# First loads, fc low parts, LayerNorm chains and wi/wo copies of a four-layer residual kernel rearranged

## What was changed

- The three index loads stand first on SyncE's queue, each with its own semaphore; tile 0's x is loaded by ScalarE's queue. `first_loads` issues the b0 and b1 rows ahead of w1.
- The folded bias leaves `w_fold` and becomes a stage of its own, `b_fold`, after l1a. fc1_0's transposes move ahead of l1a. The prologue's PSUM areas are written out by hand.
- The low parts of fc1_0 and fc1_1 are subtracted by VectorE instead of GpSimd; fc2_0's stays on GpSimd and waits there for tile 0's x2_tok.
- The chains of tiles 1, 2 and 3 are spread over more rounds, and low-rank sums, the turned wi/wo pieces and batch 1's weights get other rounds. The turned wi/wo pieces are copied from PSUM by ScalarE instead of VectorE.
- `KEEP_WARM` goes from 6 to 10 matmuls ahead of tile 0's ln_out.

```diff
-KEEP_WARM = 6, 0
+KEEP_WARM = 10, 0
...
-    plan = [("x_in", 0), ("b0", 0), ("w_diag", 0), ("x_in_lo", 0), ("w_fold", 0), ("w_plain", w0_), ("w_fold_lo", 0),
-            ("w_hi", w0_), ("w_lo", w0_), ("w_adapt", 0), ("l1a", 0), ("h1", 0), ("h1_lo", 0), ("l0", 0), ("x1_copy", 0), ("l1b", 0), ("s", 0),
-            ("bias", 0), ("w_plain", fc1_0), ("w_hi", fc1_0), ("stats", 0), ("w_lo", fc1_0), ("x_in", 1),
-            ("w_plain", fc2_0), ("w_hi", fc2_0), ("centre", 0), ("w_lo", fc2_0), ("x2_tok", 0), ("ln_out", 0), ("x2_hi", 0),
-            ("x2_lo", 0), ("x2", 0), ("x_in_lo", 1)]
+    plan = [("x_in", 0), ("w_diag", 0), ("x_in_lo", 0), ("w_fold", 0), ("w_plain", w0_), ("w_fold_lo", 0),
+            ("w_hi", w0_), ("w_lo", w0_), ("w_plain", fc1_0), ("b0", 0), ("l1a", 0), ("b_fold", 0), ("w_adapt", 0), ("h1", 0),
+            ("h1_lo", 0), ("l0", 0), ("w_hi", fc1_0), ("w_lo", fc1_0), ("x1_copy", 0), ("l1b", 0), ("s", 0),
+            ("bias", 0), ("x_in", 1), ("w_plain", fc2_0), ("stats", 0), ("w_hi", fc2_0), ("centre", 0), ("x2_tok", 0),
+            ("w_lo", fc2_0), ("ln_out", 0), ("x2_hi", 0), ("x2_lo", 0), ("x2", 0), ("x_in_lo", 1)]
...
-                         ("stats", 4), ("centre", 5), ("x2_tok", 5), ("ln_out", 6), ("x2_hi", 6), ("x2_lo", 7), ("x2", 7)):
+                         ("l1b", 4), ("s", 4), ("stats", 5), ("centre", 6), ("x2_tok", 7), ("ln_out", 8), ("x2_hi", 8),
+                         ("x2_lo", 9), ("x2", 9)):
...
-    for at, name in ((1, "l1a"), (1, "h1"), (1, "h1_lo"), (2, "l0"), (2, "x1_copy"), (2, "l1b"), (2, "s"), (3, "stats"), (3, "centre"), (4, "x2_tok"),
-                     (4, "ln_out"), (5, "x2_hi"), (5, "x2_lo"), (6, "x2")):
+    for at, name in ((1, "l1a"), (1, "h1"), (1, "h1_lo"), (2, "l0"), (2, "x1_copy"), (2, "l1b"), (3, "s"), (4, "stats"),
+                     (5, "centre"), (5, "x2_tok"), (6, "ln_out"), (6, "x2_hi"), (7, "x2_lo"), (7, "x2")):
         put(at, name, 1)
-    put(5, "lora_a", 0)
-    put(6, "w_turn", (0, "wi_0"))
-    put(7, "w_turn", (0, "wi_1"))
+    put(3, "lora_a", 0)
+    for at, piece in ((3, "wi_0"), (8, "wi_1"), (12, "wo_0"), (14, "wo_1")):
+        put(at, "w_turn", (0, piece))
...
-    put_front(2, 15)
-    put_front(3, 29)
+    put_front(2, 14)
+    put_front(3, 30)
     put(25, "lora_a", 1)
-    put(31, "lora_b_wi", 1)
-    put(33, "lora_b_wo", 1)
+    put(40, "lora_b_wi", 1)
+    put(41, "lora_b_wo", 1)
...
-BY_POOL = [(0, piece) for piece in ("fc1_0", "fc2_0", "fc1_1")]
+BY_POOL = [(0, "fc2_0")]
...
# first_loads: b0 and b1 rows ahead of w1
+            q.dma_start(b0_raw[0:K, b, :], as_rows(b0[bass.ds(subj, 1)])).then_inc(b0_loaded[b], 16)
+            for half in range(2):
+                q.dma_start(b0_raw[K:K + 1, b, half * A:(half + 1) * A], b1[bass.ds(lang, 1)]).then_inc(b0_loaded[b], 16)
             for half in range(2):
                 q.dma_start(w1_raw[:, :, half * A:(half + 1) * A],
                             w1[bass.ds(lang, 1)].rearrange("a (k p) n -> p (a k) n", p=P)).then_inc(fold_loaded[b], 16)
...
# SyncE
-            sp.dma_start(idx[0:1, 0:B], subj_idx.rearrange("(a b) -> a b", a=1)).then_inc(subj_loaded, 16)
-            load_x(0)
-            for n, source in ((1, lang_idx), (2, exp_idx)):
-                sp.dma_start(idx[0:1, n * B:(n + 1) * B], source.rearrange("(a b) -> a b", a=1)).then_inc(idx_loaded, 16)
+            for n, (source, done) in enumerate(((subj_idx, subj_loaded), (lang_idx, lang_loaded), (exp_idx, exp_loaded))):
+                sp.dma_start(idx[0:1, n * B:(n + 1) * B], source.rearrange("(a b) -> a b", a=1)).then_inc(done, 16)
...
# ScalarE
+            act.dma_start(x_tok[:, 0], x_rows[0:TOKENS, :].rearrange("(i p) d -> p i d", p=P)).then_inc(x_loaded[0], 16)
...
+                elif name == "w_turn":
+                    fn(raw[:, SLOT[arg]], source, ACT.Copy).then_inc(turned, 1)
...
# GpSimd, fc2_0's low part
                     pool.wait_ge(plain_copied, n + 1)
+
+                    pool.wait_ge(x2_tok_full, BLK)
                     hi, lo = plain_dest(arg[1])
```

More of the change, by code:

```diff
@@ L62, in put_front @@
     def put_front(tile, first):
-        for name, at in (("x_in", 0), ("x_in_lo", 1), ("l1a", 2), ("h1", 2), ("h1_lo", 3), ("l0", 3), ("x1_copy", 3), ("l1b", 4), ("s", 4),
-                         ("stats", 4), ("centre", 5), ("x2_tok", 5), ("ln_out", 6), ("x2_hi", 6), ("x2_lo", 7), ("x2", 7)):
+        for name, at in (("x_in", 0), ("x_in_lo", 1), ("l1a", 2), ("h1", 2), ("h1_lo", 3), ("l0", 3), ("x1_copy", 3),
+                         ("l1b", 4), ("s", 4), ("stats", 5), ("centre", 6), ("x2_tok", 7), ("ln_out", 8), ("x2_hi", 8),
+                         ("x2_lo", 9), ("x2", 9)):
             put(first + at, name, tile)
@@ L74, in make_plan @@
             put(at, name, piece)
-    for at, name in ((1, "l1a"), (1, "h1"), (1, "h1_lo"), (2, "l0"), (2, "x1_copy"), (2, "l1b"), (2, "s"), (3, "stats"), (3, "centre"), (4, "x2_tok"),
-                     (4, "ln_out"), (5, "x2_hi"), (5, "x2_lo"), (6, "x2")):
+    for at, name in ((1, "l1a"), (1, "h1"), (1, "h1_lo"), (2, "l0"), (2, "x1_copy"), (2, "l1b"), (3, "s"), (4, "stats"),
+                     (5, "centre"), (5, "x2_tok"), (6, "ln_out"), (6, "x2_hi"), (7, "x2_lo"), (7, "x2")):
         put(at, name, 1)
-    put(5, "lora_a", 0)
-    put(6, "w_turn", (0, "wi_0"))
-    put(7, "w_turn", (0, "wi_1"))
+    put(3, "lora_a", 0)
+    for at, piece in ((3, "wi_0"), (8, "wi_1"), (12, "wo_0"), (14, "wo_1")):
+        put(at, "w_turn", (0, piece))
     put(8, "lora_b_wi", 0)
     put(9, "lora_b_wo", 0)
+    put(7, "w_adapt", 1)
     put(9, "b0", 1)
     put(10, "bias", 1)
[L85 to L88, removed]
     put(10, "w_diag", 1)
@@ L91, in make_plan @@
     put(11, "w_fold_lo", 1)
-    for at, piece in ((13, "w0"), (18, "fc2_1")):
+    put(12, "b_fold", 1)
+    for at, piece in ((11, "wi_0"), (13, "wo_0"), (15, "wi_1"), (16, "wo_1")):
+        put_lora_sum(at, 0, piece)
+    for at, piece in ((12, "w0"), (24, "fc2_1")):
         put(at, "w_plain", (1, piece))
@@ L95, in make_plan @@
         put(at + 1, "w_lo", (1, piece))
-    put(7, "w_adapt", 1)
-    put_front(2, 15)
-    put_front(3, 29)
+    put_front(2, 14)
+    put_front(3, 30)
     put(25, "lora_a", 1)
-    put(31, "lora_b_wi", 1)
-    put(33, "lora_b_wo", 1)
+    put(40, "lora_b_wi", 1)
+    put(41, "lora_b_wo", 1)
     for n, piece in enumerate(("wi_0", "wi_1", "wo_0", "wo_1")):
-        put_lora_sum(41 + 2 * n, 1, piece)
+        put_lora_sum(43 + 2 * n, 1, piece)
     for ph, (layer, tile) in enumerate(PHASES):
@@ L123 @@
 PLAN = make_plan()
-PAIR_STAGES = ("b0", "bias", "x_in", "w_plain", "w_fold", "l0", "l1a", "l1b", "ln_out", "lora_b_wi", "lora_b_wo",
+PAIR_STAGES = ("b0", "bias", "x_in", "w_plain", "w_fold", "b_fold", "l0", "l1a", "l1b", "ln_out", "lora_b_wi", "lora_b_wo",
                "w_turn", "w_lora", "out")
@@ L134 @@
 FIRST_UP = PLAN.index(("up", 0))
-BY_POOL = [(0, piece) for piece in ("fc1_0", "fc2_0", "fc1_1")]
+BY_POOL = [(0, "fc2_0")]
+PROLOGUE_AREA = {("x_in", 0): 0, ("w_fold", 0): 2, ("w_plain", (0, "w0")): 3, ("w_plain", (0, "fc1_0")): 0, ("b0", 0): 1,
+                 ("l1a", 0): 2, ("b_fold", 0): 1, ("l0", 0): 3, ("l1b", 0): 1, ("bias", 0): 2, ("x_in", 1): 3,
+                 ("w_plain", (0, "fc2_0")): 2, ("ln_out", 0): 0}
 RELEASED_BY = {"x_in": "x_in_lo", "l1a": "h1", "l0": "x1_copy", "l1b": "s", "ln_out": "x2", "w_fold": "w_fold_lo"}
@@ L148, in make_areas @@
         at = PLAN.index(stage)
-        early = at < FIRST_UP and (name in ("w_plain", "b0", "bias", "w_fold") or stage == ("x_in", 1))
         if name == "w_plain":
@@ L155, in make_areas @@
             free = PLAN.index((RELEASED_BY.get(name, name), arg))
-        area = min((2, 3) if early else (0, 1), key=lambda a: last[a][1] if a in last else -1)
+        area = PROLOGUE_AREA[stage] if at < FIRST_UP else min((0, 1), key=lambda a: last[a][1])
         assert area not in last or last[area][1] < at, (stage, last[area])
@@ L259, in build @@
         subj_loaded = sem("subj_loaded")
-        idx_loaded = sem("idx_loaded")
+        lang_loaded, exp_loaded = sem("lang_loaded"), sem("exp_loaded")
         x_loaded = [sem(f"x_loaded{t}") for t in range(TILES)]
@@ L285, in build @@
         fold_hi, fold_lo = sem("fold_hi"), sem("fold_lo")
+        b1_folded = sem("b1_folded")
         rows_summed = sem("rows_summed")
@@ L414, in wait_released @@
             elif name == "w_fold":
-                pe.wait_ge(fold_hi, 2 * (arg + 1))
                 pe.wait_ge(fold_lo, arg + 1)
+            elif name == "b_fold":
+                pe.wait_ge(b1_folded, arg + 1)
             elif name == "w_plain":
@@ L450, in first_loads @@
                             w1[bass.ds(lang, 1)].rearrange("a (k p) n -> p (a k) n", p=P)).then_inc(fold_loaded[b], 16)
-            q.dma_start(b0_raw[0:K, b, :], as_rows(b0[bass.ds(subj, 1)])).then_inc(b0_loaded[b], 16)
-            for half in range(2):
```

(33 more changed lines are left out.)

## What the kernel has to compute

```
x = x + (x @ W0[subj].T + b0[subj])                               # layer 0, 256 -> 256
h = relu(x @ W1[lang] + b1[lang])                                 # layer 1, 256 -> 64
x = x + layernorm(x + h @ W2[lang] + b2[lang]) * gamma + beta
h = gelu(x @ fc1.T + fc1_b)                                       # layer 2, 256 -> 1024
x = x + concat(h @ fc2.T + fc2_b, h @ experts_w[exp].T + experts_b[exp])
h = relu(x @ wi.T + low-rank terms(common, subj))                 # layer 3, 256 -> 1024
x = x + (h @ wo.T + low-rank terms(common, subj))
```

## The kernel as it stood

| | before |
|---|---|
| median of 3 runs | 270.31 us (270.21 to 270.55) |
| the profiled execution's own time | 271.59 us |
| its span | 269.9 us |
| mean granted TensorE clock | 0.955 |
| TensorE (PE) busy | 242.1 us, 90% |
| VectorE (DVE) busy | 139.9 us, 52% |
| ScalarE (ACT) busy | 117.2 us, 43% |
| GpSimd (POOL) busy | 50.0 us, 19% |

### Profiler output for the unedited kernel

One profiled execution on the slowest core, in us unless ns is written; L12 is line 12 of the kernel. 1 busy time (PEld: TensorE's weight loads), 2 busy tenths in 40 slices (PEclk: granted clock), 3 DMA queues, 4 the chain that ended last, 5 costly groups with the idle time before them and its releaser, 6 DMA issues.

```text
span 269.9 us, 3220 instructions
## 1 busy us (share of the span) xinstructions
PE 242.1 (90%) x1154; PEld 199.2 (74%) x1154; DVE 139.9 (52%) x216; ACT 117.2 (43%) x184; POOL 50.0 (19%) x42
## 2 busy tenths in 40 slices
PE   7098379979979999998999999679999999999994
PEld 6088368858858888886888888468888888888882
DVE  2115942865576679659345626962273445225322
ACT  2126449328646366613364573324255633212211
POOL 3330901112700362301015000100004450000000
PEclk9759959999989999999999999979999999999999
DMA  5753512934120030000004000000004000001302
GB/s 166 226 160 78 151 32 94 213 68 68 44 53 2 1 78 2 0 0 0 2 0 78 1 2 0 0 1 0 2 11 67 2 0 0 0 0 28 53 0 78
DMA packets 30985, 11.89 MB, mean 44 GB/s; under 512 B 23910, under 2 KB 29882, under 8 KB 30970
## 3 DMA queue, kind: packets, MB, share of 16 engines
q1 hardware_dynamic: 30162, 11.55, 17.8%
q10 hardware_dynamic: 552, 0.13, 0.2%
q0 software_dynamic: 256, 0.01, 0.1%
HBM read 9.59 MB, written 2.10 MB: 43 GB/s over the span
## 4 chain that ended last, share of the span: by engine, by line
PE 76%; DVE 13%; ACT 3%; DMA 3%; issue 2%; ACTq 1%; SPq 0%
PE acc L631 10%; PE hid_ps L631 10%; PE acc L633 10%; PE acc L632 10%; PE hid_ps L633 10%; PE hid_ps L632 10%; PE pairs L636 4%; DVE x_tok L1090 4%; DVE stats L1071 2%; DVE x_tok L1082 2%; DMA b_raw<-in_L_cond_b_dram 2%; PE pairs L742 1%; PE pairs L744 1%; PE pairs L743 1%; PE pairs L631 1%
## 5 line engine op out<-in xcount | busy, mean ns | idle before, releaser
L987 ACT ACTIVATE hid_hi<-hid_ps 128x512 fp32r<-128x512 f32 x32 | 19.1, 597 | 54.2 <-PE hid_ps L633 54.1
L982 ACT ACTIVATE hid_hi<-hid_ps,bias 128x512 fp32r<-128x512 f32 x32 | 22.1, 689 | 43.5 <-PE hid_ps L633 43.5
L1128 DVE SCALAR_TENSOR_TENSOR hid_lo<-hid_ps,hid_hi 128x512 fp32r<-128x512 f32 x32 | 21.8, 686 | 36.4 <-ACT hid_hi L987 36.3
L1008 DVE TENSOR_TENSOR hid_lo<-hid,hid_hi 128x512 fp32r<-128x512 f32 x32 | 29.1, 908 | 15.0 <-ACT hid L985 14.9
L631 PE MATMUL hid_ps<-res_hi,fc_hi 128*128 128x512 f32 x64 | 26.5, 415 | 0.9 <-DVE res_lo L1097 0.9
L631 PE MATMUL acc<-hid_hi,wo_hi 128*128 128x512 f32 x64 | 26.2, 409 | 1.1 <-DVE res L1142 1.1
L631 PE MATMUL acc<-hid_hi,fc_hi 128*128 128x512 f32 x64 | 26.5, 414 | 0.0
L632 PE MATMUL hid_ps<-res_lo,fc_hi 128*128 128x512 f32 x64 | 26.1, 408 | 0.0
L633 PE MATMUL hid_ps<-res_hi,fc_lo 128*128 128x512 f32 x64 | 26.0, 407 | 0.0
L633 PE MATMUL acc<-hid_hi,fc_lo 128*128 128x512 f32 x64 | 25.7, 401 | 0.0
L632 PE MATMUL acc<-hid_lo,wo_hi 128*128 128x512 f32 x64 | 25.7, 401 | 0.0
(11 more groups left out here) (141 smaller groups left out, 454.4 us busy)
## 6 DMA issues: line engine op xcount, KB each, us to landing
raw<-in_L_cond_fc_w_dram SPq DMA_DIRECT2D x3, 512.0 KB, 6.0
out_dram<-out_tok SPq DMA_DIRECT2D x24, 64.0 KB, 2.0
x_tok<-in_x_dram SPq DMA_DIRECT2D x2, 512.0 KB, 5.1
raw<-in_L_cond_wi_dram SPq DMA_DIRECT2D x2, 512.0 KB, 4.5
raw<-in_L_cond_wo_dram SPq DMA_DIRECT2D x2, 512.0 KB, 6.6
x_tok<-in_x_dram SPq DMA_DIRECT2D x16, 64.0 KB, 2.5
raw<-in_L_cond_weight_dram SPq DMA_DIRECT2D x2, 256.0 KB, 3.3
raw<-in_L_cond_fc_w_dram SPq DMA_DIRECT2D x2, 256.0 KB, 3.4
```

The costliest lines, as they stand in the source:

```text
L982: fn(dst, hid_ps[:, arg % 2], ACT.Gelu, bias=bias_fc1(j)).then_inc(hid_hi_s, 1)
L987: fn(dst, hid_ps[:, arg % 2], ACT.Relu).then_inc(hid_hi_s, 1)
L1008: return v.tensor_tensor(lo, whole, hi.bitcast(F32), ALU.subtract)
L1128: v.scalar_tensor_tensor(out=hid_lo[:, s], in0=hid_ps[:, arg % 2], scalar=0.0, in1=hid_hi[:, s].bitcast(F32), op0=ALU.max, op1=ALU.subtrac ...
```

## Expected

TensorE was taken to bound the kernel, losing time in waits and at half clock after long ones; 0.7 + 4.2 + 1.6 + 4 + 1 - 0.5 = 11 us gave 259.3 us, range 254.5 to 265.

## Measured

Faster: a run takes 3.0% less time than it did.

The changed kernel takes 262.39 us (260.69 to 263.43, 4 runs) against 270.26 us; the ratio is 0.9701, 95% interval 0.9649 to 0.9753. The kernel is faster by 7.9 us, as forecast in direction, and the gain is smaller than the 11 us of the sum. The profiled execution took 263.43 us itself, the slowest of the four, with a span of 261.7 us and a mean granted clock of 0.967; TensorE is busy for 239.7 us (92%), VectorE 130.4, ScalarE 117.9, GpSimd 44.4.

A forecast was written before the change was run, and what follows sets the result against it.

The forecast's parts named there:

- the 11 us of the sum: Whole kernel: the forecast gain, 0.7 + 4.2 + 1.6 + 4 + 1 - 0.5 = 11 us.
- The four x2_tok operations lose 4.2 us: Tile 0's layer norm: x2_tok, 5.85 us beside GpSimd's subtractions, loses about 4.2 us, all on the path.
- The way to slower: the pass collides with x2_lo instead: Tile 0: GpSimd's fc2_0 pass hits x2_lo, +4 us; copies delay four GELUs 1 us each; 274 us; chance of slower 0.05.
- The start gains 0.7 us: Prologue: w1 becomes the gate, some 1.5 us sooner; fc1_0's transposes ahead of l1a eat part; gain 0.7 us.
- The wait before ln_out shrinks from 4.5 to 1 us and the half clock behind it goes, 1.6 us: Tile 0: ten keep-warm matmuls cover TensorE's shortened wait; the half-clock stretch after it is halved or better, 1.6 us.
- The later tiles give 4 us and 1 us of clock: Later tiles: longer chains recover 4 us of 5.9 us of x_tok waits, plus 1 us of clock after tile 3's.
- The 1.6 us wait for lb stays: Later rounds: TensorE's 1.6 us wait for lb remains, so no gain was counted there.
- VectorE's subtractions and ScalarE's copies cost 0.5 us: VectorE's new subtractions and ScalarE's four copies: a guessed loss of 0.5 us.
- the first clock term: Tile 0, after the wait before ln_out: 4.14 us busy at clock 0.50 halved or better, gaining 1.6 us.

## Looking back

### Why the prediction was right on the direction and its gain 3 us too large

The measured gain of 7.9 us (ratio 0.9701) has two main causes, and each was shown by a run. First, GpSimd no longer holds up VectorE in tile 0's layer norm: with the fc low parts moved alone, round 0 came 3.1 us sooner, counted from the fold (w_fold, TensorE's first matmuls on w1), and the kernel took 265.29 us, ratio 0.9803. Second, the front chains of tiles 2 and 3 have more rounds: with them, batch 1's lora_b and its low-rank sums put back and all else changed, the kernel took 269.55 us, ratio 0.9955, and TensorE's waits of 1.07 and 3.13 us were there again. By the ratios these are worth 2.0% and 2.5%, together 4.5% where 3.0% was measured. Of the difference of some 4 us, 1.2 us is a wait that the second of these kernels has and neither the kernel before nor the changed one. Another 1.5 us, by the profiles, are clock: with the fc low parts alone the stretch behind TensorE's wait for lb (the low-rank factor that lora_b prepares) ran at full clock, and in the kernel before, in the changed one and in the one with the chains put back mostly at half. What is left is within the intervals of the ratios. The new order of the loads, the ten keep-warm matmuls and tile 1's longer chain were not run by themselves.

- *The four x2_tok operations lose 4.2 us.* Right, and well sized: 5.85 us fell to 1.66. The prediction spoke of a slowdown; the mechanism is an exclusive one. Without GpSimd's wait for x2_tok, its pass of 2.49 us held the first of the four for 2.56 us and left the others at 0.47. The Trainium skill, on the page "SBUF — State Buffer", section "SBUF: two separate sides", says that VectorE operations with two SBUF inputs and GpSimd operations that read SBUF compete for a port pair, that whichever starts first keeps it "for the whole instruction", and that the other fully blocks. The trace agrees: one operation held, until the pass ends. Before the change there were two passes and 5.85 us, with durations from 0.47 to 2.58 us that fit two held operations.
- *The way to slower: the pass collides with x2_lo instead.* Did not happen. x2_lo ran from 33.3 to 34.7 us beside the pass (31.9 to 34.3 us) and its two operations took no longer than in the kernel without GpSimd's wait for x2_tok, where the pass was over before them. x2_lo reads one input from PSUM and one from SBUF. The Trainium skill, on the page "SBUF — State Buffer", section "Who interferes with whom", says that a VectorE instruction with at most one SBUF input, outside the two-port modes, does not contend with GpSimd. The trace agrees: 1.41 us beside the pass, 1.54 without it.
- *The start gains 0.7 us: w1, now the last of the first loads, lets the fold begin 1.5 us sooner, and fc1_0's transposes eat part.* This is the step that failed: the start lost 1.7 us. The fold began at 13.91 us, where before the small b rows had let it begin at 13.80. In the kernel before, w1's two loads were issued from 6.2 us on and the slower took 2.7 us to land; issued behind the small rows, from 6.8 us on, the slower took 6.6 us, so w1 came as late as the last of the old order. Which other transfers held it up was not tested. Then fc1_0's transposes, at half clock, pushed l1a from 17.45 to 18.67 us, and b_fold and w_adapt ahead of h1 pushed h1 from 20.41 to 22.10. VectorE's s ended 1.7 us later than before. So round 0 came 3.0 us sooner: 4.2 from x2_tok and 0.5 between x2_tok and round 0, less 1.7. The kernel with the fc low parts alone, which keeps the old start, began round 0 as soon as the changed one, counted from the fold (20.3 us after it in both, 23.4 before): by these traces the new start gave nothing. With fc1_0's transposes moved behind l1a and w_adapt behind h1, round 0 came 0.4 to 0.9 us sooner, counted from the fold.
- *The wait before ln_out shrinks from 4.5 to 1 us and the half clock behind it goes, 1.6 us.* Too high: 0.5 us up to round 0. The wait is 2.2 us. The eight ln_out transposes behind it ran at full clock (1.09 us instead of 1.97), but TensorE then waited 1.28 us for x2_lo (0.86 before), and the first six up matmuls still ran at half clock, 0.63 us in the timeline, as before. The ten keep-warm matmuls do not cover a long wait: without GpSimd's wait for x2_tok they stood ahead of a wait of 4.3 us, and the transposes took 1.97 us again. With the fc low parts alone, and six of them, the wait was 0.7 us and the clock of that stretch 1.00. Rounds 0 to 7 gave a further 1.1 us; what in them did was not separated.
- *The later tiles give 4 us and 1 us of clock.* Right, with the size within the noise: putting the chains of tiles 2 and 3 back cost 2.5% of 270.8 us, 6.9 us, of which 1.2 is the wait that only that kernel has. But tile 1's wait stayed, 1.5 us of 1.7: GpSimd does 4.7 us of lora_a right ahead of that tile's rstd and holds VectorE's var_eps besides (1.79 us instead of 0.17). Moving lora_a three rounds on took that wait away, but TensorE then waited 1.4 us longer for lb and 1.0 us for lb_rep, and the kernel took 263.88 us.
- *The 1.6 us wait for lb stays.* Right: 1.8 us.
- *VectorE's subtractions and ScalarE's copies cost 0.5 us.* Not contradicted for the copies; the subtractions were not priced. Rounds 8 to 15 took 1.75 us longer than before, with a new wait of 1.1 us for the copy, but they hold a turned piece more and a low-rank sum less. With the copies back on VectorE the kernel took 260.95 us, ratio 0.9620 against 0.9701 (the intervals overlap by a little), and those rounds 2.1 us less; the wait for the copy stayed at 1.0 us. Some 1.5 us of this was the clock behind the wait for lb (1.00 instead of 0.58) and some 0.5 us the copies: a third kernel, the one without GpSimd's wait for x2_tok, with ScalarE copying and that stretch at 1.00, took 33.07 us for these rounds, against 34.61 in the changed kernel and 32.55 with VectorE copying. Why the clock fell in one and not in the other is not settled.

In the two profiles the start and the first clock term together fall some 3.5 us short of what was forecast for them, and the rounds behind give 5.2 us where 4.5 were forecast: these two terms make up the missing 3 us.

### What to carry to other kernels

Place a long GpSimd pass over SBUF where VectorE has no operation with two SBUF inputs on the critical path, and price a collision as one operation held to the end of the pass, not as a slowdown of all. Give a chain that ends in a TensorE stage rounds enough for its slowest engine: spreading out the chains of two tiles was worth about as much here (2.5%, of which some 0.4 is a wait that only the kernel with the chains put back has) as clearing the collision (2.0%). When small loads move to the front, ask which load becomes last, and what was put into the gap: here the fold came no sooner, and the work put between it and h1 delayed the chain.

### What the runs showed of the hardware

The fold waits for the same two 64 KB loads of w1 in six kernels that issue the same loads in the same order, and began between 11.95 and 14.01 us in their traces; the slower of the two loads took 5.0 to 6.7 us to land. In two traces with the old order, where they are issued ahead of the small rows, it took 2.7 and 3.2 us. The changed kernel's runs spread over 2.7 us and those of the kernel before beside them over 0.35, but in later runs the kernel before, with the old order, spread over 3.8 us: the new order of loads cannot be named as the cause of the spread.

A tiny VectorE operation with one SBUF input (var_eps, 128x4) was held too, 1.79 us instead of 0.17, beside a GpSimd subtraction over 32 partitions: it ended at 54.14 + 1.79 = 55.93 us, and the subtraction at 52.95 + 2.95 = 55.90. In four more kernels with lora_a in this place it took 1.08 to 1.79 us and again ended within 0.03 us of the subtraction.

Not every GpSimd operation holds VectorE for as long as the profile shows it busy: in the changed kernel GpSimd's rstd (128x4) ran from 28.78 us for 1.15 us beside the four centring operations, which have two SBUF inputs, and each of these took 0.48 us, as in the kernel with the fc low parts alone, where rstd was over before most of them. So the time that the profile gives a GpSimd operation is not always the time of the hold.

TensorE's granted clock did not follow the length of the wait alone: behind the wait for lb it was 0.57 at 78 to 82 us before the change (wait 1.6 us), 0.58 at 74 to 78 us after it (1.8 us), 1.00 with the fc low parts alone (1.6 us), and 1.00 without GpSimd's wait for x2_tok (1.8 us).
